# One ScalarE activation normalises x; VectorE makes only its shift

## The chip, the cores and the metric

The kernel runs on the 8 cores of one Trainium2 chip. The cores work apart from each other, each on its own eighth of the tokens, in one launch. A time is device microseconds of the slowest core. Names: PE is TensorE, DVE is VectorE, ACT is ScalarE, POOL is GpSimd, SP is the SyncE queue, which issues most DMAs.

## The reference

The input x is 32 sequences of 512 tokens of 256 channels, float32. Two layers follow each other, each with a layer norm ahead of it and a residual around it.

```
x = x + mamba(layernorm(x))       # its own norm with ln_w, ln_b inside
x = x + ffn(layernorm(x))

mamba(u):  xn = layernorm(u) * ln_w + ln_b
           dtr, B, C = xn @ w_xproj                 # 64, 64, 64
           delta = softplus(dtr @ w_dt + b_dt)
           h_t = exp(delta_t * A) * h_(t-1) + (delta_t * xn_t) B_t     # 256 x 64 states
           y_t = sum over states of h_t C_t
           return (y + u * Dp) @ w_out
ffn(u):    s = u @ Win + bin ; h = relu(s W1 + b1) (64 x 16) ; g = h W2 + b2 ; g @ Wout + bout
```

The two norms ahead of the first layer (that of the block and that inside the layer) need one mean and two factors of each token: x_ln = (x - mean) * r0 and, for the second, x_ln times a further factor r1, which is put on the diagonal of a matrix.

## The kernel before

A core has 2048 tokens, in TILES = 16 tiles of 128. The recurrence is a scan along time on DVE, over chunks of TC = 64 tokens, two chunks k = 0, 1 in a tile. A chunk is cut into UNITS = 8 units, so a step r of the main loop has 16 slots (8k + s). In each slot PE fills exponent_ps (L572), ACT makes decay = exp(exponent) from it (L783) and places the scan's input into state (L770), and DVE scans the unit (L973, 128x1040). PE then sums y over the states (L630) for the chunk before. decay is a ring of four; PE fills the next exponent when ACT has read the last.

Everything else of a tile is spread over the slots by hand, by constants such as NORM_X = 2 (slot 2) and TURN_X = 7. There is no planner: each engine runs the same double loop over steps and slots, and issues its part of a slot in the order written; engines meet at semaphores only. In step r the following is done beside the recurrence of tile r: the norm and projections of tile r + LEAD (LEAD = 3), the softplus and the delta and dx parts of tile r + 2, and the residual and feed-forward part of tiles r - 1 and r - 2 (LAG = 2). Steps r = -3 to -1 are start-up, r = 0 to 12 still take in a new tile, and the feed-forward work starts at r = 2.

What stands around the change, by engine, in the order in which each issues it:

- SP loads the next tile into x_in when the signal normed says that x_in has been read (next_x, L495); behind it on SP come the loads of b_rows, dx_rows and delta_rows.
- DVE makes mean and variance of tile r + 4 in slots 5 to 7 (stats_of_x: L1059 to L1070). POOL makes rstd by a power (root_of_x, L1161) and the diagonal root_diag (L1165). In slot 2 of the next step, after its scan, DVE normalises: x_ln = (x_in - mean) * rstd (L1040, 128x256) and signals normed.
- PE transposes x_ln and multiplies it by root_diag in slot 7 (L673, L675), and signals x_turned. ACT scales the result in slot 8 (SCALE_X, L862, L866).
- ACT has, in slots 0 to 3, also four activations over 128x256 of the softplus: sp_e, sp_u, sp_ln, sp_r (EXP_T to RECIP_U, L804 to L817). sp_r starts the chain L366, L368, L371, L373 (softplus_sum), on DVE for r < 0 and on POOL from r = 0. In slot 4 ACT places C and, from r = 2, copies the transposed x1. In slot 8 it casts delta (DELTA_FIRST, L849), which starts POOL's chain L380, L383, L385 (rest_of_delta). Behind that POOL carries the state over (L1131) and adds bout to x1 (L1207).
- DVE copies the y sums at slots 0 and 8 (copy_y, L989, into y_tok). PE may start the next chunk's sum over y only after it. In slot 11 DVE adds the second residual into y_out (L1104), for which it waits on PE's last matmul (L748) and on POOL's L1207.

The wait on a signal is written st.of(signal, tile, count): the count's event of tile r + tile.

Of the kernel before, what the change touches and what calls it, by code (L numbers as in the profile page):

```python
# [22 lines left out]
ALU = mybir.AluOpType  # L23
ACT = mybir.ActivationFunctionType
# [26 lines left out]
def build(nc, x, per_row, x_proj, dt_proj, out_proj, bout, out, NS, M, INNER):  # L51

    TOKENS, D = x.shape
    P = 128
# [19 lines left out]
    LEAD, LAG = 3, 2  # L74
# [4 lines left out]
    FIRST_STATS_X, STATS_X, NORM_X, TURN_X, SCALE_X = 0, (5, 6, 7), 2, 7, 8  # L79
# [19 lines left out]
    with ctx:  # L99
        def sb(name, shape, dt=F32):  # L100
            return ctx.enter_context(nc.sbuf_tensor(name, shape, dt))

        def sig(name, per_tile=1):
            return Signal(ctx.enter_context(nc.semaphore(name)), per_tile, TILES)
# [17 lines left out]
        x_in = sb("x_in", [P, D])  # L122
        x_ln = sb("x_ln", [P, D])
# [30 lines left out]
        moments = sb("moments", [P, 3, 2])  # L154
        rstd = sb("rstd", [P, 3, 2])
# [8 lines left out]
        def parts_of(packed, shapes):  # L164

            views, at = [], 0
            for a, b in shapes:
                views.append(packed[:, at:at + a * b].rearrange("p (a b) -> p a b", a=a))
                at += a * b
            assert at == packed.shape[1]  # L170
            return views
# [6 lines left out]
        out_proj_sb = sb("out_proj_sb", list(out_proj.shape))  # L178
        wout_sb, win_sb, fout_sb = parts_of(out_proj_sb, ((H2, D), (H2, P), (1, D)))
        x_rec = sb("x_rec", [P, 1])  # L180
        minus_half = sb("minus_half", [P, 2])

        def ps(name, shape):
# [40 lines left out]
        x_loaded = sig("x_loaded", 16)  # L224
        stats_made = sig("stats_made", 5)
        rstd_made = sig("rstd_made")
        normed = sig("normed")
        root_placed = sig("root_placed")
        x_turned = sig("x_turned")
# [166 lines left out]
        def first_of_all(st):  # L396

            return st.r + OLD == 0
# [33 lines left out]
        def write_dx(queue, st):  # L432
            queue.wait_ge(*st.of(dx_last, 2))
            for g in range(G):
                queue.dma_start(token_group(dx_dram[st.r + 2], g),
                             dx_parts[g:P:G, :, :, :].rearrange("p h a c -> p (h a) c")
                             ).then_inc(dx_written.handle, 16)
# [315 lines left out]
        def _(act):  # L753
# [84 lines left out]
            def prepare(st, slot):  # L838

                if first_of_all(st) and slot == PROJECT - 1:  # L840
                    write_dx(act, st)
                if st.r == -1 and slot == LOAD_FIRST_DX:
                    act.wait_ge(rows_zeroed.handle, 1)
                    load_dx(act, st, 0)
                if is_tile(st.r + OLD):
                    if slot == (dx_slot(st) + 1 if first_of_all(st) else DELTA_FIRST):
                        act.wait_ge(*st.of(softplus_steps, OLD, 4))
                        act.wait_ge(*st.of(delta_written, OLD - 1))
                        act.activation(delta_parts[:, 0, :, :], sp_t[:, :, :], ACT.Copy).then_inc(delta_cast.handle, 1)  # L849
                    if slot == dx_slot(st):  # L850
                        act.wait_ge(*st.of(dx_turned, OLD))
                        act.wait_ge(*st.of(dx_written, OLD - 1))
                        act.activation(by_row_groups(dx_parts[:, :, 0, :]), dx_in_psum(), ACT.Copy)\
                           .then_inc(dx_cast.handle, 1)
                if not is_tile(st.r + LEAD):
                    return
                if slot == SCALE_X:
                    act.wait_ge(*st.of(x_turned, LEAD))
                    act.wait_ge(*st.of(softplus_steps, LEAD - 2))
                    act.wait_ge(*st.of(z_made, -1, 0))  # L860
                    for h in range(H2):
                        act.activation(xn_t[:, (st.r + LEAD) % 2, h, :], tr_ps[:, (2 + h) * P:(3 + h) * P],  # L862
                                       ACT.Identity, bias=by_half[:, 1, h:h + 1], scale=by_half[:, 0, h:h + 1])\
                           .then_inc(x_scaled.handle, 1)
                    for h in range(H2):
                        act.activation(xd_t[:, (st.r + LEAD) % RING, h, :], tr_ps[:, h * P:(h + 1) * P],  # L866
                                       ACT.Copy, scale=by_half[:, 2, h:h + 1]).then_inc(x_scaled.handle, 1)
                if slot == PROJECT:
                    act.wait_ge(*st.of(projected, LEAD))
                    act.activation(dtr_t[0:RANK, :], proj_ps[0:RANK, 0:P], ACT.Copy).then_inc(proj_copied.handle, 1)  # L870
                    act.wait_ge(*st.of(c_placed, LEAD - C_RING))
                    act.activation(c_t[RANK:P, (st.r + LEAD) % C_RING, :], proj_ps[RANK:P, 0:P], ACT.Copy)\
                       .then_inc(proj_copied.handle, 1)
                    act.wait_ge(*st.of(b_written, LEAD - 1))
                    act.activation(both_blocks(0), b_in_psum().unsqueeze(1).broadcast_to([P, H2, NS]), ACT.Copy)\
                       .then_inc(b_cast.handle, 1)
                if slot == (B_MIDDLE if st.r >= 0 else PROJECT + 1):
                    act.wait_ge(*st.of(b_rest, LEAD))
                    act.activation(both_blocks(1), b_tok[:, :].unsqueeze(1).broadcast_to([P, H2, NS]), ACT.Copy)\
                       .then_inc(b_cast.handle, 1)  # L880
# [28 lines left out]
        def _(dve):  # L909
# [99 lines left out]
            def prepare(st, slot):  # L1009
                r = st.r  # L1010
                if r == -LEAD and slot == NORM_X + 1:
                    split_a()
                for unit in first_units(st, slot):
                    if unit % 2:
                        place_first(unit)
                if is_tile(r + OLD):
                    if slot == (LN_U if r < 0 else REST_U):
                        softplus_rest_of_u(dve, st)
                    if r < 0 and slot == RECIP_U:
                        softplus_sum(dve, st)  # L1020
                if is_tile(r + OLD) and slot == (dx_slot(st) + 1 if first_of_all(st) else DX_REST):
                    dve.wait_ge(*st.of(dx_cast, OLD))
                    dve.wait_ge(*st.of(dx_last, OLD - 1))
                    dve.tensor_tensor(by_row_groups(dx_tok[:, :, :]), dx_in_psum(), by_row_groups(dx_parts[:, :, 0, :]),
                                      ALU.subtract).then_inc(dx_rest.handle, 1)
                    if first_of_all(st):
                        rest_of_dx(dve, st)
                        rest_of_delta(dve, st)
                if slot == FIRST_STATS_X and r <= 0:
                    for part in range(3):  # L1030
                        stats_of_x(st, LEAD, part)
                for part in range(3):
                    if slot == STATS_X[part] and r >= 0 and is_tile(r + LEAD + 1):
                        stats_of_x(st, LEAD + 1, part)
                if not is_tile(r + LEAD):
                    return
                if slot == NORM_X:
                    dve.wait_ge(*st.of(rstd_made, LEAD))
                    dve.wait_ge(*st.of(x_turned, LEAD - 1))
                    dve.scalar_tensor_tensor(x_ln[:, :], x_in[:, :], moments[:, 0, 0:1],  # L1040
                                             rstd[:, 1, 0:1].broadcast_to([P, D]), ALU.subtract, ALU.mult)\
                       .then_inc(normed.handle, 1)

                if slot == (B_REST if r >= 0 else PROJECT):
                    dve.wait_ge(*st.of(b_cast, LEAD, 1))
                    dve.wait_ge(*st.of(b_last, LEAD - 1))
                    dve.tensor_tensor(b_tok[:, :], b_in_psum(), b_parts[:, 0, 0, 0:NS], ALU.subtract)\
                       .then_inc(b_rest.handle, 1)
                if slot == (B_LAST if r >= 0 else PROJECT + 1):
                    dve.wait_ge(*st.of(b_cast, LEAD))  # L1050
                    dve.wait_ge(*st.of(b_rest, LEAD))
                    dve.tensor_tensor(both_blocks(2), b_tok[:, :].unsqueeze(1).broadcast_to([P, H2, NS]),
                                      both_blocks(1), ALU.subtract).then_inc(b_last.handle, 1)
# [225 lines left out]
```

## Time and profile before

| | |
|---|---|
| time, 3 runs | 758.75 us median, 757.39 to 758.78 |
| the profiled execution | 757.1 us, of which the span of the slowest core is 755.3 us |
| spans of the 8 cores | 750.2 to 755.3 us, slowest core 4 |
| busy, of the span | PE 87%, DVE 92%, ACT 87%, POOL 75% |
| DVE scans L973 | 256, 615.9 us busy |
| ACT L770 and L783 | 248 and 252, 277.3 and 262.2 us busy |
| DVE x_ln L1040 | 16, median 0.456 us |

The span goes from the first to the last instruction of a core. A busy share counts the time in which an instruction was under way; two neighbours overlap a little, so how long an operation holds its engine is read from its start to the next one's start. An idle time in brackets stands ahead of the instruction that ended it, with the one that released it as inferred; "issue" means that the profile shows no releaser. Of a wait for several signals the last by the profile is named.

### The profile page before, as it was taken

The page shows a single profiled execution, that of the slowest core. Times are in us where ns is not written, and L with a number is a line of the kernel's source. Part 1 is how long each engine was busy: PE and PEld are TensorE (multiplying, and loading weights), DVE is VectorE, ACT ScalarE, POOL GpSimd, SP SyncE. Part 2 cuts the span into 40 slices and gives each one's busy share as a digit, 9 for nine tenths or more (in the row PEclk, how much of TensorE's full clock was granted, in tenths as well). Part 3 has the DMA queues.
Part 4 walks back from the last instruction along what each step waited for, and adds up shares of the span by engine and source line. Part 5 has one row for each costly group of instructions (what it writes and reads, how often), then busy time and mean ns, then how long its engine had stood idle before and what let it go on. Part 6 is the DMA issues. An engine that isn't in the chain of part 4 may idle for free.

```text
span 755.3 us, 16971 instructions; the slowest of 8 cores (750.2 to 755.3 us)
## 1 busy us (share of the span) xinstructions
PE 657.1 (87%) x6560; PEld 344.3 (46%) x6560; DVE 695.3 (92%) x599; ACT 653.9 (87%) x990; POOL 562.8 (75%) x310
## 2 busy tenths in 40 slices
PE   2456989899898999999899989989898999899896
PEld 2313435454454545444454545445454544444365
DVE  7369999999999999999999999999999999989991
ACT  3468998999999999998989999998999999798933
POOL 8729879797988889797988979798897959601110
PEclk9997999999999999999999999999999999999999
DMA  3522222222222222222222122222221222121000
GB/s 90 116 73 74 53 72 57 58 68 59 78 51 78 60 64 62 66 71 50 78 61 69 56 67 69 54 81 56 71 64 52 67 57 75 39 72 39 25 16 15
DMA packets 72510, 46.95 MB, mean 62 GB/s; under 512 B 56421, under 2 KB 63014, under 8 KB 72358
## 3 DMA queue, kind: packets, MB, share of 16 engines
q1 hardware_dynamic: 70634, 44.03, 21.3%
q10 hardware_dynamic: 1348, 1.25, 0.6%
q8 instruction: 52, 0.85, 0.5%
q0 software_dynamic: 448, 0.59, 0.4%
q14 instruction: 28, 0.23, 0.1%
HBM read 34.11 MB, written 11.73 MB: 61 GB/s over the span
## 4 chain that ended last, share of the span: by engine, by line
DVE 42%; issue 18%; POOL 16%; PE 10%; ACT 10%; DMA 2%; ACTq 1%; DVEq 0%; POOLq 0%
DVE state L973 35%; POOL sp_t L380 4%; POOL delta_parts_sb L385 4%; ACT decay L783 4%; PE y_ps L630 4%; POOL delta_parts_sb L383 4%; POOL state L1131 3%; ACT hidden L903 2%; PE input_ps L591 2%; PE exponent_ps L572 2%; ACT state L770 1%; DMA dx_rows<-dx_parts 1%; POOL dx_rows L1155 1%; DVE sp_c L359 1%; DMA dx_parts<-dx_parts_sb 1%
## 5 line engine op out<-in xcount | busy, mean ns | idle before, releaser
L973 DVE TENSOR_TENSOR_SCAN state<-decay,state 128x1040 f32<-128x1040 f32 x256 | 615.9, 2431 | 10.9 <-ACT decay L783 7.5
L770 ACT ACTIVATE state<-input_ps 128x1024 f32<-128x1024 f32 x248 | 277.3, 1118 | 43.7 <-PE input_ps L591 39.9
L630 PE MATMUL y_ps<-state,c_cols 128*32 128x128 f32 x3968 | 280.8, 411 | 26.4 <-DVE y_tok L989 23.3
L783 ACT ACTIVATE decay<-exponent_ps 128x1024 f32<-128x1024 f32 x252 | 262.2, 1040 | 4.9 <-PE exponent_ps L572 4.3
L572 PE MATMUL exponent_ps<-delta_rows,a_rows 128*128 128x256 bf16 x1008 | 154.6, 276 | 33.6 <-ACT decay L783 32.1
L630 PEld LDWEIGHTS y_ps<-state,c_cols 128*32 128x32 f32 x3968 | 124.3, 119 | 111.5 <-issue 79.8
L591 PE MATMUL input_ps<-dx_rows,b_rows 128*128 128x512 bf16 x504 | 155.0, 390 | 2.0 <-ACT state L770 1.5
L1131 POOL COPY state<-state 128x64 f32<-128x64 f32 x56 | 96.0, 1715 | 74.9 <-DVE state L973 74.9
L572 PEld LDWEIGHTS exponent_ps<-delta_rows,a_rows 128*128 128x128 bf16 x1008 | 87.0, 98 | 108.5 <-ACT decay L783 85.1
L591 PEld LDWEIGHTS input_ps<-dx_rows,b_rows 128*128 128x128 bf16 x504 | 29.2, 98 | 111.9 <-issue 83.5
L350 POOL TENSOR_SCALAR x_ln<-x,moments,rstd 128x256 f32<-128x256 f32 x14 | 67.4, 4813 | 1.5
L366 POOL TENSOR_TENSOR sp_c<-sp_c,sp_r 128x256 f32<-128x256 f32 x14 | 34.5, 2466 | 38.0 <-ACT sp_r L817 38.0
L903 ACT ACTIVATE hidden<-post_ps,hidden_bias,per_row_sb 128x128 f32<-128x128 f32 x120 | 50.1, 496 | 5.2 <-PE post_ps L731 4.8
L393 POOL TENSOR_TENSOR dx_parts_sb<-dx_tok,dx_parts_sb 128x256 bf16<-128x256 f32 x15 | 39.3, 2622 | 1.2
L385 POOL TENSOR_TENSOR delta_parts_sb<-sp_t,delta_parts_sb 128x256 bf16<-128x256 f32 x15 | 38.5, 2567 | 1.2
L380 POOL TENSOR_TENSOR sp_t<-sp_t,delta_parts_sb 128x256 f32<-128x256 f32 x15 | 34.8, 2323 | 4.1 <-ACT delta_parts_sb L849 4.1
L371 POOL TENSOR_TENSOR sp_t<-sp_t,sp_c 128x256 f32<-128x256 f32 x14 | 36.9, 2637 | 1.1
L373 POOL TENSOR_TENSOR sp_e<-sp_t,xn_t 128x256 f32<-128x256 f32 x14 | 36.8, 2628 | 1.1
L368 POOL TENSOR_TENSOR sp_c<-sp_ln,sp_c 128x256 f32<-128x256 f32 x14 | 36.8, 2628 | 1.1
L1161 POOL TENSOR_TENSOR rstd<-rstd,minus_half 128x2 f32<-128x2 f32 x16 | 21.3, 1334 | 18.3 <-DVE rstd L1070 18.3
L1165 POOL TENSOR_SCALAR root_diag<-ident,rstd 128x128 f32<-128x128 f32 x16 | 33.3, 2082 | 1.6
L383 POOL CAST delta_parts_sb<-sp_t 128x256 bf16<-128x256 f32 x15 | 32.2, 2146 | 1.0
(129 smaller groups left out, 571.3 us busy)
## 6 DMA issues: line engine op xcount, KB each, us to landing
b_rows<-b_parts SPq DMA_DIRECT2D x128, 72.0 KB
delta_rows<-delta_parts SPq DMA_DIRECT2D x256, 36.0 KB
dx_rows<-dx_parts SPq DMA_DIRECT2D x124, 72.0 KB
b_parts<-b_parts_sb SPq DMA_DIRECT2D x64, 48.0 KB, 1.9
delta_parts<-delta_parts_sb SPq DMA_DIRECT2D x32, 96.0 KB, 2.2
dx_parts<-dx_parts_sb SPq DMA_DIRECT2D x60, 48.0 KB, 2.0
x_in<-in_x SPq DMA_DIRECT2D x16, 128.0 KB, 2.3
x_res<-in_x SPq DMA_DIRECT2D x16, 128.0 KB, 2.2
```

The lines of the kernel that those rows point to most:

```text
L350: eng.tensor_scalar(dst[:, :], src[:, :], moments[:, n, 0:1], rstd[:, n, 1:2], ALU.subtract, ALU.mult).then_inc(signal.handle, 1)
L380: eng.tensor_tensor(sp_t[:, :, :], sp_t[:, :, :], delta_parts[:, 0, :, :], ALU.subtract)\
L383: eng.tensor_copy(delta_parts[:, 1, :, :], sp_t[:, :, :]).then_inc(delta_rest.handle, 1)
L385: eng.tensor_tensor(delta_parts[:, 2, :, :], sp_t[:, :, :], delta_parts[:, 1, :, :], ALU.subtract)\
L572: last = mm(exponent_of(st, k, s)[:, (q % 4) * G * TC:(q % 4 + 1) * G * TC], a_rows[:, q, :], delta_rows[:, s // 4, :, q % (QD // 2), :], ...
L591: last = mm(filled[:, n * 512:(n + 1) * 512], b_rows[:, kn, q, :], dx_rows[:, kn, :, q, :], start=True, stop=True)
L630: last = mm(y_ps[32 * g:32 * g + 32, 0:P], c_cols[:, kp, t, :], state[:, kp, :, 1 + G * (2 * s + n) + g], start=(s == 0 and n == 0), stop= ...
L770: act.activation(state[:, (k + 1) % 2, :, 1 + 2 * G * s:1 + 2 * G * (s + 1)], filled[:, :].rearrange("p (t d) -> p d t", t=2 * G), ACT.Copy)\
L783: act.activation(decay[:, s % 4, :, 1:W], exponent_of(st, k, s)[:, :].rearrange("p (d t) -> p d t", t=TC), ACT.Exp).then_inc(decay_made.ha ...
L903: act.activation(hidden[:, n, :], post[:, 0:P], ACT.Relu, bias=hidden_bias[:, n:n + 1], scale=by_pair[:, 0, n:n + 1]).then_inc(hidden_made ...
L973: dve.tensor_tensor_scan(stretch, decay[:, s % 4, :, :].rearrange("p d t -> p (d t)"), stretch, 0.0, ALU.mult, ALU.add).then_inc(scanned.h ...
L1131: pool.tensor_copy(dst, state[:, k, ch, W - 1]).then_inc(carried.handle, 1)
```

## The change

DVE no longer makes x_ln. In slot 2 it makes x_shift = -mean * rstd, one column of 128 rows, and signals x_shifted. ACT makes x_ln = Identity(rstd * x_in + x_shift) in one activation, and signals normed; it does so in slot 3, behind sp_r, for r >= 0, and in slot 2, behind sp_ln and ahead of sp_r, for r < 0. The wait for x_turned of the tile before goes over to ACT. DVE waits for the last tile's normed instead, so that it doesn't overwrite x_shift. Nothing else is changed.

```diff
--- before.py
+++ after.py
@@ -178,6 +178,7 @@
         out_proj_sb = sb("out_proj_sb", list(out_proj.shape))
         wout_sb, win_sb, fout_sb = parts_of(out_proj_sb, ((H2, D), (H2, P), (1, D)))
         x_rec = sb("x_rec", [P, 1])
+        x_shift = sb("x_shift", [P, 1])
         minus_half = sb("minus_half", [P, 2])
 
         def ps(name, shape):
@@ -224,6 +225,7 @@
         x_loaded = sig("x_loaded", 16)
         stats_made = sig("stats_made", 5)
         rstd_made = sig("rstd_made")
+        x_shifted = sig("x_shifted")
         normed = sig("normed")
         root_placed = sig("root_placed")
         x_turned = sig("x_turned")
@@ -854,6 +856,11 @@
                            .then_inc(dx_cast.handle, 1)
                 if not is_tile(st.r + LEAD):
                     return
+                if slot == NORM_X + (st.r >= 0):
+                    act.wait_ge(*st.of(x_shifted, LEAD))
+                    act.wait_ge(*st.of(x_turned, LEAD - 1))
+                    act.activation(x_ln[:, :], x_in[:, :], ACT.Identity, bias=x_shift[:, 0:1], scale=rstd[:, 1, 0:1])\
+                       .then_inc(normed.handle, 1)
                 if slot == SCALE_X:
                     act.wait_ge(*st.of(x_turned, LEAD))
                     act.wait_ge(*st.of(softplus_steps, LEAD - 2))
@@ -1036,10 +1043,9 @@
                     return
                 if slot == NORM_X:
                     dve.wait_ge(*st.of(rstd_made, LEAD))
-                    dve.wait_ge(*st.of(x_turned, LEAD - 1))
-                    dve.scalar_tensor_tensor(x_ln[:, :], x_in[:, :], moments[:, 0, 0:1],
-                                             rstd[:, 1, 0:1].broadcast_to([P, D]), ALU.subtract, ALU.mult)\
-                       .then_inc(normed.handle, 1)
+                    dve.wait_ge(*st.of(normed, LEAD - 1))
+                    dve.scalar_tensor_tensor(x_shift[:, :], moments[:, 0, 0:1], -1.0, rstd[:, 1, 0:1],
+                                             ALU.mult, ALU.mult).then_inc(x_shifted.handle, 1)
 
                 if slot == (B_REST if r >= 0 else PROJECT):
                     dve.wait_ge(*st.of(b_cast, LEAD, 1))
```

## Rows read from the trace of the kernel before

**Rows 1.** Busy time of each engine over the span, from the page: us, share, instructions.

```profile
PE 657.1 (87%) x6560; PEld 344.3 (46%) x6560; DVE 695.3 (92%) x599; ACT 653.9 (87%) x990; POOL 562.8 (75%) x310
```

**Rows 2.** Span and granted TensorE clock by core.

```profile
core 0: 753.6 us, clock 0.988
...
core 4: 755.3 us, clock 0.989
```

**Rows 3.** Waits of core 4 from 100 to 570 us: total us, times, longest.

```profile
DVE y_out L1104 <- issue: 6.9, 10, 0.7
```

**Rows 4.** DVE in order of time, core 4: start, length, line, operands, idle before.

```profile
184.82 0.45 DVE L1040 SCALAR_TENSOR_TENSOR x_ln<-x_in,moments,rstd 128x256 f32<-128x256 f32 x1
...
264.29 0.29 DVE L989 COPY y_tok<-y_ps 128x128 f32<-128x128 f32 x1
...
271.68 0.46 DVE L1040 SCALAR_TENSOR_TENSOR x_ln<-x_in,moments,rstd 128x256 f32<-128x256 f32 x1
272.06 2.31 DVE L973 TENSOR_TENSOR_SCAN state<-decay,state 128x1040 f32<-128x1040 f32 x1
...
288.43 2.32 DVE L973 TENSOR_TENSOR_SCAN state<-decay,state 128x1040 f32<-128x1040 f32 x1 [0.46 <-ACT decay L783]
...
296.81 0.43 DVE L1104 TENSOR_TENSOR y_out<-post_ps,x 128x256 f32<-128x256 f32 x1 [0.69 <-issue]
```

**Rows 5.** ACT in order of time, core 4.

```profile
266.39 1.12 ACT L770 ACTIVATE state<-input_ps 128x1024 f32<-128x1024 f32 x1 [0.92 <-PE input_ps L591]
...
272.02 0.41 ACT L817 ACTIVATE sp_r<-sp_ln 128x256 f32<-128x256 f32 x1
272.32 1.01 ACT L783 ACTIVATE decay<-exponent_ps 128x1024 f32<-128x1024 f32 x1
...
285.40 0.87 ACT L862 ACTIVATE xn_t<-tr_ps,per_row_sb 128x128 f32<-128x128 f32 x2
286.09 0.69 ACT L866 ACTIVATE xd_t<-tr_ps,per_row_sb 128x128 f32<-128x128 f32 x2
...
287.27 1.12 ACT L783 ACTIVATE decay<-exponent_ps 128x1024 f32<-128x1024 f32 x1
```

**Rows 6.** DVE in order of time, core 0.

```profile
186.13 0.46 DVE L1040 SCALAR_TENSOR_TENSOR x_ln<-x_in,moments,rstd 128x256 f32<-128x256 f32 x1
...
264.86 0.29 DVE L989 COPY y_tok<-y_ps 128x128 f32<-128x128 f32 x1
...
272.46 0.46 DVE L1040 SCALAR_TENSOR_TENSOR x_ln<-x_in,moments,rstd 128x256 f32<-128x256 f32 x1
...
286.42 5.04 DVE L973 TENSOR_TENSOR_SCAN state<-decay,state 128x1040 f32<-128x1040 f32 x2
...
296.99 0.42 DVE L1104 TENSOR_TENSOR y_out<-post_ps,x 128x256 f32<-128x256 f32 x1 [0.43 <-PE post_ps L748]
```

**Rows 7.** ACT in order of time, core 0.

```profile
287.84 1.15 ACT L783 ACTIVATE decay<-exponent_ps 128x1024 f32<-128x1024 f32 x1
```

**Rows 8.** POOL in order of time, core 4.

```profile
285.65 2.79 POOL L380 TENSOR_TENSOR sp_t<-sp_t,delta_parts_sb 128x256 f32<-128x256 f32 x1 [0.32 <-ACT delta_parts_sb L849]
...
296.00 0.72 POOL L1207 TENSOR_TENSOR x<-x,bout_sb 128x256 f32<-128x256 f32 x1
```

**Rows 9.** POOL in order of time, core 0.

```profile
286.23 0.68 POOL L380 TENSOR_TENSOR sp_t<-sp_t,delta_parts_sb 128x256 f32<-128x256 f32 x1
...
294.16 2.74 POOL L1207 TENSOR_TENSOR x<-x,bout_sb 128x256 f32<-128x256 f32 x1
```

**Rows 10.** DVE groups by form: count, busy us, mean ns, idle before.

```profile
L1070 DVE TENSOR_SCALAR rstd<-x_rec,moments 128x1 f32<-128x1 f32 x16 | 3.4, 214 | 0.6
```

**Rows 11.** ACT in order of time, core 4, start-up.

```profile
15.64 0.42 ACT L817 ACTIVATE sp_r<-sp_ln 128x256 f32<-128x256 f32 x1
```

**Rows 12.** DVE in order of time, core 4, start-up.

```profile
15.86 0.48 DVE L1040 SCALAR_TENSOR_TENSOR x_ln<-x_in,moments,rstd 128x256 f32<-128x256 f32 x1 [0.24 <-POOL rstd L1161]
16.27 0.42 DVE L366 TENSOR_TENSOR sp_c<-sp_c,sp_r 128x256 f32<-128x256 f32 x1
```

## The prediction

> **What bounds the kernel now.** I read four views in this order. The busy shares come first: VectorE (DVE) is busy 92% of the span, TensorE (PE) and ScalarE (ACT) 87% each [rows 1]. By this alone DVE is the limit and anything taken off it is gain. The shares are an average, though, so the second view is the waits of DVE in the steady part, steps r=2 to r=12. Core 4, the slowest at 755.3 us [rows 2], has ten waits of 0.69 us ahead of y_out [rows 3, 4] and one of nearly 0.5 us in each step ahead of the scan of slot 9, released by ACT's decay [rows 4]. DVE is therefore not bound from end to end: it is released by something else twice in a step.
>
> The third view, the engines in order of time over one step, shows what. At slot 0 DVE copies y (y_tok, L989, at 264.29). PE can only then start the next sum over y, and behind it on PE's queue stands the matmul that fills input_ps, for which ACT waits: it sat idle 0.92 us and placed input 0 at 266.39 [rows 5]. From there to the end of decay 9 at 287.27 + 1.12 = 288.39 the view marks no idle time on ACT: it runs one activation after the other. DVE starts scan 9 at 288.43, after 0.46 us of idling, released by that decay [rows 4, 5]. So the step is a loop of two sections: from y_tok to decay 9, which ACT sets (288.39 - 264.29 = 24.10 us), and from scan 9 to the next y_tok, which DVE sets. Core 0 says the same: from y_tok at 264.86 to the end of decay 9 at 287.84 + 1.15 = 288.99 are 24.13 us [rows 6, 7]; its two scans 8 and 9 last 5.04 us in the merged row, and since a pair without a gap would take about 2 x 2.3 = 4.6 us (the single scans of [rows 4]), some 0.3 to 0.4 us of that is the same wait for decay 9, too short to be shown.
>
> The step lasts (271.68 - 184.82) / 2 = 43.43 us on core 4 [rows 4] and (272.46 - 186.13) / 2 = 43.17 us on core 0 [rows 6]. The difference is the wait before y_out, 0.69 against 0.43 us, and the fourth view, GpSimd (POOL) in order of time, explains it. y_out waits for POOL's x1 + bout (L1207): it ends at 296.00 + 0.72 = 296.72 on core 4, where y_out starts at 296.81 [rows 4, 8], and at 294.16 + 2.74 = 296.90 on core 0, where y_out starts at 296.99 [rows 6, 9]. The profile names PE or "issue" there; the times fit POOL. POOL's operations of this kind last either 0.7 or 2.7 us: L380 took 0.68 us on core 0, starting 0.19 us before the scan at 286.42, and 2.79 us on core 4 [rows 6, 8, 9]. POOL works in the gaps between DVE's scans, and its chain moves by whole gaps.
>
> **The change part by part.**
>
> *DVE, slot 2.* Sixteen normalisations of 128x256 go, one per tile. Each holds DVE from 271.68 to 272.06, 0.38 us [rows 4]. In their place stands one operation on one column. The nearest row is the 128x1 tensor_scalar of L1070, 0.21 us long [rows 10]; bounds are 0.1 us (it overlaps its neighbours by about the 0.08 us by which x_ln does) and 0.21 us. I take 0.15, so DVE gets 0.38 - 0.15 = 0.23 us a tile, 0.17 to 0.28. In r=2 to 12 it gets them in the section that ACT sets, between y_tok and decay 9. They lengthen the wait before scan 9 and shorten nothing. Only in r=0 and r=1, before the feed-forward work gives ACT its load, is DVE the limit there: worth up to 2 x 0.23. In r=0, however, ACT's slot 3 comes well before DVE's slot 2 ends, and ACT would now stand in that wait with its later decays behind it, so I count one of the two: -0.25 us.
>
> *ACT, slot 3.* It gains an activation over 128x256 with a scale and a bias read from columns, between sp_r (L817) and decay 4. The trace has no such form. sp_r, as wide but with constants, holds ACT from 272.02 to 272.32, 0.30 us; two xn_t of half the width, with both columns, hold it 0.69 us, 0.345 each [rows 5]. Width costs (1.01 - 0.41) / (1024 - 256) = 0.0008 us a column between decay and sp_r [rows 5], so 128 more columns are 0.10 us, and I take 0.345 + 0.10 = 0.45 us. Bounds: 0.30 (columns cost nothing) and 0.69 (two xn_t). It lies on the section that ACT sets, with decay 4 to decay 9 queued behind it. That is 11 steps x 0.45 = +4.95 us, 3.3 to 7.6. ACT's own idle time further on (slots 10 to 15) is spent on PE and comes after decay 9, too late to hide it.
>
> *The new wait, ACT for x_shift.* On core 4 DVE would have x_shift by 271.68 + 0.21 = 271.89 and ACT gets there at 272.32: 0.43 us to spare [rows 4, 5]. On core 0 x_ln comes 7.60 us after y_tok, against 7.39 on core 4, so 0.22 us are left. I cost it at nothing, and name it among the rivals. Behind ACT's wait would stand decay 4, of which DVE is two scans away.
>
> *Start-up.* For r<0 the activation stands in slot 2, ahead of sp_r. In r=-2 sp_r started at 15.64, before x_ln at 15.86, and DVE's chain goes on with sp_c at 16.27 [rows 11, 12]. Now x_shift is there at about 16.05, the activation holds ACT to 16.55, sp_r ends at 17.0, and sp_c starts 0.75 us late; behind it come sp_e, the first dx and its two trips through DRAM, which the chain of waits shows as the path up to the first scan. In r=-1 the same order delays the ACT queue that loads dx_rows by 0 to 0.75 us more; I take 0.3. Start-up: +1.05 us, 0 to 1.5.
>
> *Moved dependants.* x_in's next load (SP waits for normed) starts about 1 us later, and the three groups of loads queued behind it on SP with it. Its data is wanted seven microseconds later, by bn_stats in slot 5; the transposes of x_ln are in slot 7. Nothing: were the cover gone, the statistics would stall DVE by the excess.
>
> *POOL.* L380 waits for a cast on ACT in slot 8, now 0.45 us later, while scan 8 is up to 0.23 us earlier. On core 0 it had 0.19 us to spare [rows 6, 9] and will miss its gap, as it does on core 4. But the gap before scan 9 is now wider, 0.3 + 0.45 + 0.23 = about 1 us, so POOL should get L380's end and the short cast L383 into it and come out where core 0 is today: y_out waits 0.43 us on all cores. Core 4 gains 10 x (0.69 - 0.43) = 2.6 us.
>
> **The sum.** Core 0: 753.6 + 4.95 + 1.05 - 0.25 = 759.35. Core 4: 755.3 + 4.95 + 1.05 - 0.25 - 2.6 = 758.5. The slowest is then near 759.4, 4.1 us over the profiled span. The profiled execution took 757.1 us in all, so it becomes 761.2. The median of the runs before, 758.75, is 1.65 us above the profiled one; by it the sum is 762.85. I put 762.0, between the two, 2.6 us over the span it stands for; the rivals' times below have the same 2.6 us added.
>
> **Rivals.** *B, POOL gains a whole gap.* The wider gap before scan 9 also takes L385, 0.06 us too late for it by my sum. Then x1 + bout is ready before scan 11 ends, and y_out waits only for PE: of the 0.43 us about 0.33 go. Per step +0.45 - 0.33 = 0.12, core 0 ends at 753.6 + 1.3 + 0.8 = 755.7, against 755.3 the slowest today: 758.3, no change. For it: such short and long operations on one line [rows 8, 9]. Against: it needs each of three operations to fit. The Trainium skill, SBUF — State Buffer, section "SBUF: two separate sides", says that a DVE operation with two SBUF inputs and a GpSimd one lock each other out for a whole instruction. The 0.68 and 2.79 us of the same L380 agree.
>
> *C, faster: DVE is the limit.* If ACT has slack I don't see, 13 x 0.2 = 2.6 us go, with start-up's cost +1.0: 755.3 - 1.6 + 2.6 = 756.3, or 755.3 with start-up hidden. It decides if decay 9 may come 0.45 us later without holding scan 9; on core 4 that wait is 0.46 us already, which speaks against it. The Trainium skill, Perfetto Trace Analysis, section "Optimizing Scalar/DVE Operations", advises offloading work to ScalarE when DVE is saturated. By it this kernel, with DVE at 92%, should gain; the trace agrees on the share, not on who is waited for.
>
> *D, ACT also waits for x_shift.* With 0.22 us or less to spare, a wait of about 0.25 us a step is possible: 11 x 0.25 = 2.75, 764.8.
>
> **Chances.** Forecast 0.52, B 0.21, C 0.12, D 0.15. Range: 757.0 (B with start-up hidden as well, near 757.3) to 766.0 (D, or 0.55 us for the activation); it leaves out C and the far end of D. About 0.2% is what a measurement of this kernel can tell from no change. Slower: forecast and D, 0.67, of which I leave 0.01 to no change: 0.66. Same: B and that, 0.22. Faster: C, 0.12.
>
> **What would show it.** The activation at 0.55 to 0.6 us, with decay 4 starting 0.45 us after it; DVE's wait before scan 9 at about 1.1 us on every core; y_tok to the end of decay 9 at 24.55 us; the y_out wait at 0.43 us everywhere; a step of 43.6 us; the first scan about 1 us later; ACT's wait for x_shift absent after r=0. The prediction is wrong if the step is 43.2 us or less (y_out's wait gone, or ACT's section not longer), or if ACT idles before the new activation.

## The result, and the profile after

The changed kernel takes 761.82 us (median of 11 runs, 760.27 to 763.08) against 758.75 us of the kernel before beside it (11 runs, 756.85 to 760.16). The ratio is 1.0045, with a 95% interval of 1.0033 to 1.0058: slower by 0.45%, some 3 us, where 762.0 us and slower were forecast.

The page's busy times of the slowest core, and two cores of the list of spans:

```profile
PE 660.8 (87%) x6560; PEld 344.1 (45%) x6560; DVE 691.9 (91%) x599; ACT 663.6 (87%) x1006; POOL 560.5 (74%) x310
```

```profile
core 0: 756.1 us, clock 0.991
core 1: 760.7 us, clock 0.993
```

Against [rows 1] DVE has 3.4 us less and ACT 9.7 us more: 16 activations of 0.6 us. The shares hardly moved, and the kernel lost time although its busiest engine has less to do. Why is seen in one step of core 1. DVE in order of time, in the columns of [rows 4]; in this kernel L996 is copy_y, L1047 the new shift, L980 the scan, L1110 y_out:

```profile
231.72 0.13 DVE L1047 SCALAR_TENSOR_TENSOR x_shift<-moments,rstd 128x1 f32<-128x1 f32 x1
...
267.75 0.29 DVE L996 COPY y_tok<-y_ps 128x128 f32<-128x128 f32 x1
...
275.35 0.13 DVE L1047 SCALAR_TENSOR_TENSOR x_shift<-moments,rstd 128x1 f32<-128x1 f32 x1
275.40 2.31 DVE L980 TENSOR_TENSOR_SCAN state<-decay,state 128x1040 f32<-128x1040 f32 x1
...
289.29 2.33 DVE L980 TENSOR_TENSOR_SCAN state<-decay,state 128x1040 f32<-128x1040 f32 x1 [0.25 <-issue]
292.37 2.35 DVE L980 TENSOR_TENSOR_SCAN state<-decay,state 128x1040 f32<-128x1040 f32 x1 [0.76 <-ACT decay L785]
...
300.25 0.42 DVE L1110 TENSOR_TENSOR y_out<-post_ps,x 128x256 f32<-128x256 f32 x1 [0.43 <-PE post_ps L750]
```

ACT over the same stretch:

```profile
275.44 0.41 ACT L819 ACTIVATE sp_r<-sp_ln 128x256 f32<-128x256 f32 x1
275.74 0.59 ACT L862 ACTIVATE x_ln<-x_in,x_shift,rstd 128x256 f32<-128x256 f32 x1
276.24 1.01 ACT L785 ACTIVATE decay<-exponent_ps 128x1024 f32<-128x1024 f32 x1
...
288.04 1.16 ACT L772 ACTIVATE state<-input_ps 128x1024 f32<-128x1024 f32 x1
...
291.20 1.14 ACT L785 ACTIVATE decay<-exponent_ps 128x1024 f32<-128x1024 f32 x1
```

The new activation holds ACT from 275.74 to 276.24, 0.50 us. From y_tok at 267.75 to the end of decay 9 at 291.20 + 1.14 = 292.34 are 24.59 us; it was 24.10 and 24.13 on cores 4 and 0 [rows 4 to 7]. DVE is early now and stands idle twice: 0.25 us before scan 8, which starts at 289.29 when place 7 has ended (288.04 + 1.16 = 289.20), and 0.76 us before scan 9. The two together are the wait that was forecast as one. The step is 275.35 - 231.72 = 43.63 us, and the mean step of each core lies between 43.60 and 43.67; before, six cores had 43.13 to 43.21, core 4 had 43.44, and core 5 changed from 43.44 to 43.13 on the way.

The Trainium skill, ScalarE: Activation LUTs, section "What ACT_TABLE_LOAD costs", gives an activation 186 ns, 93 ns more for each operand that points to a column, and 0.833 ns a column, less 93 ns where it follows another. An estimate by it is 585 ns for this one, 492 of them held. The trace has 589 to 604 ns over 16, and 0.50 us held.

POOL, same core (L382 is the L380 of before, L1213 the L1207):

```profile
289.58 2.50 POOL L382 TENSOR_TENSOR sp_t<-sp_t,delta_parts_sb 128x256 f32<-128x256 f32 x1 [0.94 <-ACT delta_parts_sb L851]
...
297.42 2.74 POOL L1213 TENSOR_TENSOR x<-x,bout_sb 128x256 f32<-128x256 f32 x1
```

POOL's first subtraction misses its place of [rows 9] and waits for ACT's cast, but it ends at 292.08 inside DVE's gap before scan 9. L1213 ends at 300.16 and y_out starts at 300.25, 0.43 us after DVE was free, on all eight cores. Core 4's 0.69 of [rows 3, 4] is gone.

### The profile page after: what moved, and what is told of

Same layout as the page of the kernel before. It is cut to its first block, busy times and chain, and to the rows that moved or that the text cites. A ratio compares the mean times of both kernels' runs of the same rounds, so it can differ in the third digit from the quotient of the medians.

```text
span 760.7 us, 17003 instructions; the slowest of 8 cores (755.7 to 760.7 us)
## 1 busy us (share of the span) xinstructions
PE 660.8 (87%) x6560; PEld 344.1 (45%) x6560; DVE 691.9 (91%) x599; ACT 663.6 (87%) x1006; POOL 560.5 (74%) x310
## 4 chain that ended last, share of the span: by engine, by line
DVE 40%; PE 27%; issue 13%; ACT 13%; POOL 4%; DMA 1%; ACTq 0%; DVEq 0%; POOLq 0%
DVE state L980 36%; PE y_ps L632 11%; PE input_ps L593 6%; PE exponent_ps L574 5%; ACT decay L785 4%; ACT state L772 3%; ACT hidden L910 2%; PE post_ps L717 1%; DMA dx_rows<-dx_parts 1%; ACT xn_t L869 1%; PE post_ps L744 1%; POOL dx_rows L1161 1%; DVE sp_c L361 1%; ACT delta_parts_sb L851 1%; ACT xd_t L873 1%
## 5 line engine op out<-in xcount | busy, mean ns | idle before, releaser
L980 DVE TENSOR_TENSOR_SCAN state<-decay,state 128x1040 f32<-128x1040 f32 x256 | 613.1, 2421 | 19.2 <-ACT decay L785 11.4
L593 PE MATMUL input_ps<-dx_rows,b_rows 128*128 128x512 bf16 x504 | 156.9, 394 | 1.3 <-ACT state L772 1.0
L1137 POOL COPY state<-state 128x64 f32<-128x64 f32 x56 | 98.1, 1752 | 75.3 <-DVE state L980 75.3
L352 POOL TENSOR_SCALAR x_ln<-x,moments,rstd 128x256 f32<-128x256 f32 x14 | 69.5, 4965 | 1.5
L368 POOL TENSOR_TENSOR sp_c<-sp_c,sp_r 128x256 f32<-128x256 f32 x14 | 32.1, 2293 | 33.7 <-ACT sp_r L819 33.7
L382 POOL TENSOR_TENSOR sp_t<-sp_t,delta_parts_sb 128x256 f32<-128x256 f32 x15 | 32.0, 2135 | 11.5 <-ACT delta_parts_sb L851 11.4
L387 POOL TENSOR_TENSOR delta_parts_sb<-sp_t,delta_parts_sb 128x256 bf16<-128x256 f32 x15 | 36.8, 2451 | 1.2
L1213 POOL TENSOR_TENSOR x<-x,bout_sb 128x256 f32<-128x256 f32 x15 | 33.1, 2206 | 0.5 <-DVE x_ln L352 0.5
```

Source lines behind the costliest of these rows:

```text
L352: eng.tensor_scalar(dst[:, :], src[:, :], moments[:, n, 0:1], rstd[:, n, 1:2], ALU.subtract, ALU.mult).then_inc(signal.handle, 1)
L593: last = mm(filled[:, n * 512:(n + 1) * 512], b_rows[:, kn, q, :], dx_rows[:, kn, :, q, :], start=True, stop=True)
L980: dve.tensor_tensor_scan(stretch, decay[:, s % 4, :, :].rearrange("p d t -> p (d t)"), stretch, 0.0, ALU.mult, ALU.add).then_inc(scanned.h ...
L1137: pool.tensor_copy(dst, state[:, k, ch, W - 1]).then_inc(carried.handle, 1)
```

## Experiments

Each kernel was timed in five rounds beside the kernel before on the same chip. "Step" is the mean over steps of a core, as a range over the cores. For the runs that the argument compares, one step of core 1 is taken apart at the end of this section.

**1. ACT's share alone.** The kernel before plus one activation of the new form on a spare tile (the lines that allocate and fill the tile are left out here):

```diff
+                if slot == 3 and st.r >= 0:
+                    act.activation(spare[:, :], spare[:, :], ACT.Identity,
+                                   bias=by_half[:, 1, 0:1], scale=by_half[:, 0, 0:1])
```

> The kernel before, with x_ln still made by VectorE, and one activation added on ScalarE in slot 3 of each step r = 0 to 12: 128x256, scale and bias from columns, on a spare tile that nobody reads, no wait. My theory (ScalarE sets the section from y_tok to the end of decay 9): the step goes from 43.15 to about 43.65 us, the section from 24.1 to 24.6 us, the run 4 to 5 us over the kernel before, like the changed kernel. Rival (the loss came from the new wait between VectorE and ScalarE, or from something that x_shift displaced, not from ScalarE's time): within 1 us of the kernel before.

Measured: 761.07 us, ratio 1.0053 (1.0033 to 1.0073), steps 43.59 to 43.67. DVE, core 1:

```profile
289.19 2.36 DVE L978 TENSOR_TENSOR_SCAN state<-decay,state 128x1040 f32<-128x1040 f32 x1 [0.75 <-ACT decay L784]
```

The ratio is 4 us, the medians differ by 3.4 us (761.07 against 757.65), where 4 to 5 us were expected. DVE still makes x_ln here and start-up is that of before, so the longer step of the change is there in full without anything taken from DVE. Its whole ratio can't be compared term by term: the change has a start-up loss and a gain in r = 0 and 1 besides, which this kernel lacks.

**2. The same activation in slot 10**, behind decay 9 (`slot == 10`).

> The same added activation on the spare tile, but in slot 10, between ScalarE's place of unit 9 and decay 11, where ScalarE has 0.56 us of idle time behind it. My theory: it lies outside the section that ScalarE sets; the step stays at 43.15 to 43.25 us and the run within 1 us of the kernel before. Rival (ScalarE's total busy time counts, wherever it lies): step 43.65 us, 4 to 5 us slower.

Measured: 759.55 us, ratio 1.0025 (1.0011 to 1.0038), steps 43.31 to 43.37: +0.18 us instead of +0.46. The wait for input_ps right behind the activation, 0.55 us before, is gone, but one of 0.24 us appears one input later. Place matters as forecast, but the cover is not full: a partial miss, since a step of 43.15 to 43.25 and a time within 1 us of before (757.65) were expected. What holds the rest isn't shown.

**3. DVE's share alone.** DVE makes x_shift only. The kernel leaves the normalisation of x out: x_ln is filled with ones once, and everything behind it runs on them.

```diff
-                    dve.scalar_tensor_tensor(x_ln[:, :], x_in[:, :], moments[:, 0, 0:1],
-                                             rstd[:, 1, 0:1].broadcast_to([P, D]), ALU.subtract, ALU.mult)\
-                       .then_inc(normed.handle, 1)
+                    dve.scalar_tensor_tensor(x_shift[:, :], moments[:, 0, 0:1], -1.0, rstd[:, 1, 0:1],
+                                             ALU.mult, ALU.mult).then_inc(normed.handle, 1)
```

> The kernel before, with VectorE's normalisation replaced by the one-column x_shift, and x_ln left as a constant tile (the normalisation of x is left out; everything behind it runs on the constant). My theory: VectorE waits longer ahead of scan 9 and the step stays at 43.15 us; at most 0.5 us off the run, from r = 0 and 1. Rival (VectorE is the limit, as its 92% says): 13 x 0.25 to 0.3 = 3.3 to 3.9 us faster, step 42.9 us.

Measured: 756.10 us, ratio 0.9984 (0.9964 to 1.0003), steps 43.13 to 43.18. DVE, core 1, scans 8 and 9:

```profile
284.48 2.31 DVE L975 TENSOR_TENSOR_SCAN state<-decay,state 128x1040 f32<-128x1040 f32 x1
287.40 2.50 DVE L975 TENSOR_TENSOR_SCAN state<-decay,state 128x1040 f32<-128x1040 f32 x1 [0.60 <-ACT decay L784]
```

The relief turned into a wait before scan 9; the steady step kept its length. The time is 1.2 us below before by the ratio, where at most 0.5 was expected, but the interval holds 1.

**4. The start-up order.** The changed kernel with the activation in slot 3, behind sp_r, for r < 0 too.

```diff
-                if slot == NORM_X + (st.r >= 0):
+                if slot == NORM_X + 1:
```

> The changed kernel, with the activation in slot 3, behind sp_r, in the start-up steps too. My theory: sp_c of r = -2 starts right behind x_shift again, 0.75 us earlier than in the changed kernel, and the run is 0.5 to 1.5 us shorter than the changed kernel's, that is 2.5 to 3.5 us over the kernel before. Rival (start-up's delay is hidden by the DMAs and the memsets): no difference to the changed kernel, 3 to 4 us over the kernel before.

Measured: 759.80 us, ratio 1.0025 (1.0012 to 1.0038), steps 43.61 to 43.64. The steady state is that of the changed kernel, and the ratio is 0.2% lower: some 1.5 us of the change's loss are start-up, from two comparisons whose intervals overlap (1.0033 to 1.0038). The traces bear out most of it: from the first sp_c to the second are 11.84 us before, 13.00 in the changed kernel and 11.67 here, each the mean of eight cores.

**5 and 6. Relieving ACT.** The scaling pieces xn_t and xd_t, 1.2 us of ACT's section, go one slot on, in the kernel before and in the changed one.

```diff
-    FIRST_STATS_X, STATS_X, NORM_X, TURN_X, SCALE_X = 0, (5, 6, 7), 2, 7, 8
+    FIRST_STATS_X, STATS_X, NORM_X, TURN_X, SCALE_X = 0, (5, 6, 7), 2, 7, 9
```

> The kernel before with one constant changed: the four activations of SCALE_X (1.2 us of ScalarE) go from slot 8 to slot 9, behind decay 9. My theory: decay 9 comes 1.2 us earlier, VectorE no longer waits ahead of scan 9 (0.3 to 0.4 us hidden in its merged row on most cores), the section from y_tok to decay 9 is VectorE's, and the step goes from 43.15 to about 42.85 us: 3 to 4 us faster than the kernel before. Rival (PE's transpose of y in slot 10, which waits for SCALE_X, or y_out's wait takes it back): 43.15 us, no change.

> The changed kernel with the same constant changed. My theory: with ScalarE's 1.2 us gone from the section, the change's 0.50 us there is covered and VectorE's relief of 0.33 us a step counts at last: step 42.5 to 42.6 us, 3 to 4 us faster than before_scale9 and 6 to 7 us faster than the kernel before, start-up's loss taken off. Rival (ScalarE or PE still sets the section): a step of 42.85 us or more, no faster than before_scale9.

Measured: 759.72 us, ratio 1.0023 (1.0009 to 1.0036), steps 43.20 to 43.25; and 762.60 us, ratio 1.0051 (1.0034 to 1.0067), steps 43.52 to 43.58. Both miss: nothing was gained. What was overlooked is in the kernel before itself. Core 0, the scan of slot 8 by itself, which [rows 6] show merged with the next:

```profile
286.42 2.67 DVE L973 TENSOR_TENSOR_SCAN state<-decay,state 128x1040 f32<-128x1040 f32 x1
```

It ends at 289.09, after decay 9 (288.99, [rows 7]). No wait for ACT hides in the merged row: the scan is 0.36 us longer than the 2.31 of [rows 4], beside POOL's L380, which here took the 0.68 us of [rows 9]. So on six cores the two engines were tied. DVE came to scan 9 at 24.2 us after y_tok and ACT finished decay 9 at 24.13. In experiment 5 decay 9 comes 1.2 us earlier and DVE holds scan 9 where it was, since scan 8 of core 1 is as long as before:

```profile
288.25 2.67 DVE L973 TENSOR_TENSOR_SCAN state<-decay,state 128x1040 f32<-128x1040 f32 x1
```

But the edit did not relieve ACT either. The pieces now stand in front of decay 10, and scan 10 waits for that. ACT, then DVE, core 1 of experiment 5:

```profile
291.37 0.81 ACT L862 ACTIVATE xn_t<-tr_ps,per_row_sb 128x128 f32<-128x128 f32 x2
...
292.56 1.06 ACT L783 ACTIVATE decay<-exponent_ps 128x1024 f32<-128x1024 f32 x1
```

```profile
293.65 4.59 DVE L973 TENSOR_TENSOR_SCAN state<-decay,state 128x1040 f32<-128x1040 f32 x2
```

Decay 10 ends at 293.62, scan 10 starts at 293.65. In all five kernels with SCALE_X = 9 (5, 6, 8, 10, 11) scan 10 starts 0.03 us after the end of decay 10 in the middle one of 88 steps of the eight cores, and in the other kernels never less than 0.40 us after it. None of the five therefore shows what the step is with ACT out of the way. The 0.2% that experiment 5 loses stands mostly in the first steps: r = 0 takes 42.5 us instead of 41.3 to 42.3.

In experiment 6 the wait before scan 9 is gone too, and comes back in other forms. Scan 8 waits 0.46 us for ACT's place 7. POOL's first subtraction waits 1.14 us for its cast, scans 9 and 11 last 2.73 us (2.35 in the changed kernel), and y_out waits 0.69 us:

```profile
286.88 2.51 POOL L382 TENSOR_TENSOR sp_t<-sp_t,delta_parts_sb 128x256 f32<-128x256 f32 x1 [1.14 <-ACT delta_parts_sb L851]
```

```profile
286.60 4.97 DVE L980 TENSOR_TENSOR_SCAN state<-decay,state 128x1040 f32<-128x1040 f32 x2 [0.46 <-issue]
...
291.81 4.97 DVE L980 TENSOR_TENSOR_SCAN state<-decay,state 128x1040 f32<-128x1040 f32 x2
...
297.65 0.42 DVE L1110 TENSOR_TENSOR y_out<-post_ps,x 128x256 f32<-128x256 f32 x1 [0.69 <-issue]
```

**7 and 8. Another place for the activation.** POOL instead of DVE makes x_shift right behind rstd, and ACT normalises in slot 0 for r >= 1, where it waits for PE anyway; experiment 8 adds SCALE_X = 9.

```diff
-                if slot == NORM_X + (st.r >= 0):
+                if slot == (NORM_X + 1 if st.r <= 0 else 0):
...
+                pool.tensor_scalar(x_shift[:, :], moments[:, 0, 0:1], rstd[:, 1, 0:1], -1.0, ALU.mult, ALU.mult)\
+                    .then_inc(x_shifted.handle, 1)
```

> The changed kernel with x_shift made by GpSimd right behind rstd, and the activation on ScalarE in slot 0 for r = 1 to 12, ahead of the 0.55 to 0.9 us that ScalarE waits for PE there (slot 3 for r up to 0). My theory: the wait takes up most of the 0.50 us; the section is back at 24.1 to 24.3 us, the step at 43.2 to 43.3 us, within 2 us of the kernel before. Rival (the decay made later in slot 1 holds PE and comes back in full): 43.6 us, as the changed kernel.

> The kernel early with SCALE_X in slot 9. My theory: VectorE sets the whole step, without x_ln and x_shift: 42.45 to 42.6 us, the fastest of the four, 7 us or more faster than the kernel before. Rival: POOL, with one operation more, or y_out's wait keeps it at after_scale9's step or above.

Measured: 758.88 us, ratio 1.0015 (1.0003 to 1.0027), steps 43.16 to 43.22, as expected; and 758.25 us, ratio 1.0005 (0.9994 to 1.0017), steps 43.05 to 43.13, where 42.45 to 42.6 was expected. In slot 0 the activation costs the steady state nothing (x_shift, 0.05 us, went from DVE to POOL besides); ACT's wait for input_ps there had room for it:

```profile
267.99 0.41 ACT L806 ACTIVATE sp_e<-sp_ln 128x256 f32<-128x256 f32 x1
268.29 0.60 ACT L862 ACTIVATE x_ln<-x_in,x_shift,rstd 128x256 f32<-128x256 f32 x1
268.78 1.02 ACT L785 ACTIVATE decay<-exponent_ps 128x1024 f32<-128x1024 f32 x1
269.95 1.11 ACT L772 ACTIVATE state<-input_ps 128x1024 f32<-128x1024 f32 x1
```

Experiment 8 has both edits and is the best of the kernels that normalise on ACT, yet it only equals the kernel before. Here too scan 10 waits for decay 10, which ends at 291.60:

```profile
290.55 1.05 ACT L785 ACTIVATE decay<-exponent_ps 128x1024 f32<-128x1024 f32 x1
```

```profile
291.63 5.09 DVE L980 TENSOR_TENSOR_SCAN state<-decay,state 128x1040 f32<-128x1040 f32 x2
```

**9 to 11. Is it a tie, and what gives the time back?** One POOL operation, the first subtraction of delta's residual, is cut to one column; then the same with SCALE_X = 9; then experiment 3 with SCALE_X = 9.

```diff
-            eng.tensor_tensor(sp_t[:, :, :], sp_t[:, :, :], delta_parts[:, 0, :, :], ALU.subtract)\
+            eng.tensor_tensor(sp_t[:, 0, 0:1], sp_t[:, 0, 0:1], delta_parts[:, 0, 0, 0:1], ALU.subtract)\
```

> The kernel before with GpSimd's first subtraction of delta's residual (L380) done on one column instead of 256, so the residual parts of delta are not those of the reference. In the trace of before, that operation lies beside scan 8 (2.67 us there, 2.31 where nothing of GpSimd is beside it). Theory (ScalarE and VectorE are tied in this section on six cores): scan 8 falls to 2.31 to 2.4, a wait of 0.2 to 0.4 for decay 9 appears before scan 9, the step stays 43.10 to 43.20, time within 1 us of before. Rival (VectorE alone set the step): step 42.8, time 4 us below before.

> The same small subtraction, and ScalarE's scaling pieces (SCALE_X) in slot 9 instead of 8, so that both engines are relieved at once: each alone moved nothing. The residual parts of delta are again not those of the reference. Theory: scan 8 is 2.31 to 2.4 without a wait before scan 9, the step 42.80 to 42.90, time 3 to 4 us below before. Rival (a third thing, TensorE or GpSimd's queue, holds the step): step stays 43.1 to 43.2.

> VectorE makes only the shift, nothing normalises x (x_ln is constant, as in the earlier run), and the scaling pieces are in slot 9: again both relieved, now by 0.33 on VectorE and 0.68 on ScalarE. Theory: no wait before scan 9; step 42.75 to 42.9 as long as no further scan gets a GpSimd operation beside it, each of which gives 0.36 to 0.42 back; time 3 to 4 us below before. If the step is 43.0 or more, the sum of the 16 scans must be above the 39.2 of before.

Experiment 9 came out as the tie has it: 756.90 us, ratio 0.9985 (0.9974 to 0.9997), steps 43.11 to 43.22. Scan 8 lost its 0.36 us, a wait for decay 9 took the place, and the step stayed. Core 1:

```profile
283.68 2.31 DVE L973 TENSOR_TENSOR_SCAN state<-decay,state 128x1040 f32<-128x1040 f32 x1
286.24 2.32 DVE L973 TENSOR_TENSOR_SCAN state<-decay,state 128x1040 f32<-128x1040 f32 x1 [0.25 <-ACT decay L783]
```

Experiment 10 missed: 757.70 us, ratio 0.9996 (0.9985 to 1.0006), steps 43.20 to 43.25 where 42.80 to 42.90 was expected. ACT is still waited for, one scan later. DVE, then ACT, core 1:

```profile
291.98 5.23 DVE L973 TENSOR_TENSOR_SCAN state<-decay,state 128x1040 f32<-128x1040 f32 x2 [0.40 <-ACT decay L783]
```

```profile
289.71 0.81 ACT L862 ACTIVATE xn_t<-tr_ps,per_row_sb 128x128 f32<-128x128 f32 x2
290.40 0.64 ACT L866 ACTIVATE xd_t<-tr_ps,per_row_sb 128x128 f32<-128x128 f32 x2
290.90 1.05 ACT L783 ACTIVATE decay<-exponent_ps 128x1024 f32<-128x1024 f32 x1
```

The pieces moved out from in front of decay 9 now stand in front of decay 10, which ends at 291.95. The edit of experiments 5 and 6 had not taken the work out of ACT's section but moved its end. Experiment 11: 756.49 us, ratio 0.9987 (0.9974 to 1.0001), steps 42.96 to 43.00. It missed as well: 3 to 4 us below before were expected. The 16 scans together are above 39.2 us, as the expectation asks of a step of 43.0 or more (42.96 on core 1): scans 9 and 10 last 2.73 and 2.77 us. Scan 10, at 289.16, again starts 0.03 us after decay 10 ends.

**12. A second dose.** Experiment 1 with a second spare activation in slot 6 (`slot in (3, 6)`).

> The kernel before with a spare activation of 128x256 in ScalarE's slot 3 and another in slot 6 of each step. The one in slot 3 alone gave steps of 43.59 to 43.67 and a ratio of 1.0053. Theory (between the wait before scan 2 and the end of decay 9 ScalarE is the limit, and nothing covers it any more after the first): the second costs its full 0.50 wherever in the section it stands, step 44.1 to 44.2, ratio 1.012 to 1.0145. Rival (VectorE's or GpSimd's slack takes part of it): step 43.7 to 43.9, ratio 1.007 to 1.010.

Measured: 768.87 us against 757.70, ratio 1.0138 (1.0115 to 1.0161), steps 44.10 to 44.14: the second costs its full 0.50 us.

**One step taken apart.** Core 1, from the sp_c of one step to that of the next near 270 us. "Scans" adds the lengths of the 16 scans, each read by itself; "waits" adds the idle times that the trace marks on DVE; it marks none of the 0.13 us that DVE loses before scan 10 in experiments 5 and 11.

| kernel | step | scans | waits |
|---|---|---|---|
| before | 43.19 | 39.19 | 0.43 |
| changed | 43.64 | 38.77 | 1.44 |
| 1, spare in slot 3 | 43.66 | 38.77 | 1.18 |
| 12, spare in slots 3 and 6 | 44.17 | 38.80 | 1.72 |
| 3, DVE alone | 43.16 | 38.91 | 1.03 |
| 7, activation in slot 0 | 43.10 | 38.80 | 1.14 |
| 9, small subtraction | 43.14 | 38.71 | 0.84 |
| 5, SCALE_X 9 | 43.23 | 39.12 | 0.43 |
| 6, changed, SCALE_X 9 | 43.50 | 39.22 | 1.15 |
| 10, small subtraction, SCALE_X 9 | 43.21 | 39.08 | 0.63 |
| 8, slot 0, SCALE_X 9 | 42.99 | 39.56 | 0.43 |
| 11, DVE alone, SCALE_X 9 | 42.96 | 39.46 | 0.43 |

Where DVE idles before scan 9, POOL's operations run in the gap and the scans sum to 38.7 to 38.9 us. Where no wait is marked but that of y_out, they sum to 39.1 to 39.6. From experiment 7 to 8 the waits fall by 0.71 us, the scans grow by 0.76, and the step gains 0.11.

That is not yet a cause. From y_tok of slot 8 to the start of scan 10 are 5.6 us in experiments 5, 8, 10 and 11, whatever the scans between them last (4.76 us for scans 8 and 9 together in experiment 10, 5.12 in 5): ACT's decay 10 sets it. So the longer scan 9 of experiment 8 (2.73 us, 2.40 in 7) costs nothing. What costs is scan 10, 2.81 us instead of 2.41, with POOL's L387 started just before it: from scan 10 to the y_tok of the next step are 16.67 us instead of 16.42, which takes back 0.25 of the 0.41 us won up to scan 10 (means of five steps of core 1). A wait taken off DVE comes back partly behind ACT and partly as longer scans; added work of ACT in slots 3 and 6 finds no cover.

## Why the prediction was right, and where it was not

**The mechanism and the steady term.** A step as a loop, with ACT's new work holding y_tok to decay 9, is borne out by experiments 1, 3 and 12. ACT's addition was 0.50 us where 0.45 was taken, the section 24.59 where 24.55 was named, and the step 43.63 where 43.6 was. That DVE's relief is worth nothing in r = 2 to 12 is experiment 3. POOL did what was forecast, cover and all: y_out waits 0.43 us everywhere, and core 4 lost its handicap.

**A reading that failed.** The prediction took 0.3 to 0.4 us of core 0's merged scans for a hidden wait for decay 9. There was none; scan 8 was long because of POOL. The forecast survived because DVE and ACT were within 0.1 us of each other. ACT's new work became the longer side by nearly all of its size (the step rose by 0.46 on core 1, for 0.50 of work), and the same move took L382 off scan 8, which gave DVE another 0.34 us for nothing. The error shows in what it led to: the expectations of experiments 5 and 6, which treated ACT as the only limit and decay 9 as its only end. That relief of ACT alone gains nothing follows from the tie but was not measured, as decay 10 holds the step in both.

**DVE's relief was under-sized.** The shift holds DVE from 275.35 to 275.40, 0.05 us, where 0.15 was taken, so the relief is 0.33 us a tile, not 0.23.

**Start-up was larger, the first steps shorter.** In r = -2 of core 4 (DVE, then ACT):

```profile
15.57 0.16 DVE L1047 SCALAR_TENSOR_TENSOR x_shift<-moments,rstd 128x1 f32<-128x1 f32 x1 [0.24 <-POOL rstd L1167]
16.70 0.43 DVE L368 TENSOR_TENSOR sp_c<-sp_c,sp_r 128x256 f32<-128x256 f32 x1 [0.97 <-ACT sp_r L819]
```

```profile
15.77 0.60 ACT L862 ACTIVATE x_ln<-x_in,x_shift,rstd 128x256 f32<-128x256 f32 x1 [0.44 <-DVE x_shift L1047]
16.27 0.40 ACT L819 ACTIVATE sp_r<-sp_ln 128x256 f32<-128x256 f32 x1
```

From the start of DVE's operation to that of sp_c are 1.13 us; they were 0.41 [rows 12]. That is +0.72 for a forecast 0.75. The first scan, though, came 2.0 us later on the mean of the eight cores (51.18 against 49.17 us) where 1.05 was put, and the cores differ among themselves by 3.7 us before and 4.7 after. Experiment 4 bears out that some 1.5 us is start-up; the rest of the 2.0 may be no more than the spread of one profiled execution. Experiment 7, with the start-up order of experiment 4, has its first scan at 51.97 us, experiment 4 at 48.45.

Against it stand r = 0 and 1, costed at -0.25 us: from the first scan to the first y_out, the mean went from 117.05 to 115.67 us, -1.4. The steps from one slot 2 to the next fell from 41.63 to 40.65 and from 42.56 to 41.71. 0.33 us of each is DVE's relief at most; of the second step, the larger part goes with TensorE's clock (below): from sp_c to sp_c it takes 41.67 and 41.66 us already on cores 4 and 5 before, which kept their clock, and 42.5 to 42.8 on the six others. Of the first, 0.65 us stays open. On the mean core the terms are +2.0 - 1.4 + 10 x 0.43 (steps of 43.64 against 43.21) + 0.1 for the end = +5.0, as the mean of the profiled spans has it (758.0 against 753.0). The sum had +5.75 for core 0, whose span grew by 2.5 us, and 758.5 for core 4, which has 758.3. The forecast total fits, with start-up and first steps wrong by near 1.0 us each in opposite directions, and that is luck. So is the last 0.2 us: the sum gave 761.2 from the profiled execution and 762.85 from the median, 762.0 was put between them, and the two came out as 762.59 and 761.82.

**The rivals.** B would have left y_out without its wait: it is 0.43 on all cores. C, DVE as the limit, was half true of six cores, which were tied, and still no gain follows from it. D: ACT waited for x_shift four times in all, 5.2 us on core 1, at start-up and in r = 0, never in the steady part:

```profile
  DVE x_shift L1047: 5.2, 4
```

The Trainium skill, Perfetto Trace Analysis, section "Optimizing Scalar/DVE Operations", says that offloading some work to ScalarE may make sense where DVE is saturated. Here it did not pay: DVE at 92% lost 0.33 us a tile to ACT, and the step grew by 0.46.

## What to carry to other kernels

Before moving work from the busiest engine, ask of each section of the loop who is waited for at its end. Two engines can be tied there, and then relief of one is worth nothing (DVE in experiments 3 and 9) while load on the one that has no gap costs in full. Work moved by a slot may only move the end of the section: read who is waited for at the next instruction too (decay 10 here). Never read a merged row for a wait: look at its instructions one by one. An operation that must move belongs where its new engine waits for something else (slot 0 here: steps of 43.16 to 43.22 us against 43.60 to 43.67), not merely where its inputs are ready.

## What the runs showed of the hardware

**A scan beside a POOL operation.** The same scan lasts 2.31 us at its shortest and up to 2.85 beside POOL's operations; L380 lasts 0.68 us when it starts 0.19 us ahead of a scan, which then takes 2.67, and 2.5 to 2.8 when it starts with a scan or in one. Cutting that one operation to a column brought scan 8 from 2.67 to 2.31 us (experiment 9). Not every POOL operation costs DVE something: beside L350, which reads one tile and lasts 5.0 us, the scans of slots 0 and 1 keep their 2.3 us. In these rows the price of meeting falls on whoever comes second. This fits the exclusive lock of the Trainium skill's page SBUF — State Buffer, section "SBUF: two separate sides".

**The TensorE clock in r = 1.** Core 1 from 108 to 124 us, before and then after (the number behind POOL's group is the granted clock):

```profile
108.00:124.00 16.00, 12.90 (x130) 6.12 (x123) 15.93 (x14) 12.49 (x18) 14.66 (x7) 0.89 0.21 67
```

```profile
108.00:124.00 16.00, 14.37 (x158) 7.29 (x151) 15.93 (x14) 14.64 (x20) 15.59 (x9) 1.00 0.26 87
```

PE in order of time, before:

```profile
113.01 1.14 PE L630 MATMUL y_ps<-state,c_cols 128*32 128x128 f32 x16 [3.10 <-DVE y_tok L989]
114.08 0.91 PE L591 MATMUL input_ps<-dx_rows,b_rows 128*128 128x512 bf16 x2
```

And after:

```profile
113.63 0.61 PE L593 MATMUL input_ps<-dx_rows,b_rows 128*128 128x512 bf16 x2
...
116.28 1.12 PE L632 MATMUL y_ps<-state,c_cols 128*32 128x128 f32 x15 [1.61 <-DVE y_tok L996]
```

Before, PE waits 3.1 us for y_tok on core 1, and a pair of input_ps right behind takes 0.91 us instead of 0.61: the granted clock is at its lower level, 1.2 GHz, for part of the stretch. Six of the eight cores show 0.89 in this window. After, PE waits 1.6 us and all eight show 1.00. First scan to first y_out takes 116.6 us on the two cores before without the fall and 117.2 to 117.7 on five of the six with it; the sixth, core 7, has 116.7. Where the fall begins isn't settled: cores 4 and 7 both wait 2.7 us before, and core 4 keeps its clock while core 7 does not; core 1 of experiment 4 waits 1.9 and shows 0.89.
